# One list of steps per engine in a four-layer attention kernel, in place of one common list

### What does this kernel compute?

```python
def _attention(x, w_qkv, w_out, b_out):
    q, k, v = jnp.split(x @ w_qkv, 3, axis=-1)
    ...
    q = _rotary(q)
    k = _rotary(k)
    attn = jax.nn.softmax(jnp.einsum('bhid,bhjd->bhij', q, k) * scale, axis=-1)
    out = jnp.einsum('bhij,bhjd->bhid', attn, v)
    ...
    return out @ w_out + b_out
for i in range(DEPTH):
    x_s = _attention(_layernorm(x, ...), spatial weights)
    x_t = _attention(_layernorm(x + x_s, ...), temporal weights)
    x = _layernorm(x_s + x_t, ln_f_g[i], ln_f_b[i]) + x
```

### Which lines change?

The common list is replaced by one list for each engine (ORDERS for the layers, TAIL for the steps behind them). In ORDERS a word is the step, the kind, the half and the group; "-" is the layer before, "+" the next one. The use of the banks is counted along each engine's own list, TensorE's first. The steps of the tail stand where they stood, up to notation. "values" on TensorE gets waits of its own for the normalised input. VectorE's one-time filling of the value tiles moves from the first "turn" to the first "project".

```diff
--- before.py
+++ after.py
@@ -86,70 +86,92 @@
 S, T, C, F, E = "s", "t", "c", "f", "e"
 
 
-def layer_steps(n):
-    p, m = n - 1, n + 1
-    order = [
-        ("bias", n, S, 0, 0), ("head", p, T, 1, 0), ("score", n, S, 0, 0), ("mix", p, T, 1, 0),
-        ("soft", n, S, 0, 0), ("rest", n, S, 0, 0), ("divide", p, T, 1, 0), ("divide", p, T, 1, 1),
-        ("out", p, T, 1, 0), ("stats", p, F, 1, 0), ("head", n, S, 0, 0), ("score", n, S, 0, 1),
-        ("soft", n, S, 0, 1), ("mix", n, S, 0, 0), ("rest", n, S, 0, 1), ("divide", n, S, 0, 0),
-        ("final", p, F, 1, 0), ("stats", n, S, 1, 0), ("head", n, S, 0, 1), ("mix", n, S, 0, 1),
-        ("divide", n, S, 0, 1), ("normal", n, S, 1, 0), ("out", n, S, 0, 0), ("bias", n, S, 1, 0),
-        ("stats", n, T, 0, 0), ("normal", n, T, 0, 0), ("turn", n, S, 1, 0), ("project", n, S, 1, 0),
-        ("turn", n, T, 0, 0), ("project", n, T, 0, 0), ("part", n, S, 1, 0), ("values", n, S, 1, 0),
-        ("values", n, T, 0, 0), ("score", n, S, 1, 0), ("soft", n, S, 1, 0), ("rest", n, S, 1, 0),
-        ("head", n, S, 1, 0), ("part", n, T, 0, 0), ("score", n, S, 1, 1), ("soft", n, S, 1, 1),
-        ("mix", n, S, 1, 0), ("rest", n, S, 1, 1), ("divide", n, S, 1, 0), ("head", n, S, 1, 1),
-        ("score", n, T, 0, 0), ("mix", n, S, 1, 1), ("soft", n, T, 0, 0), ("rest", n, T, 0, 0),
-        ("divide", n, S, 1, 1), ("out", n, S, 1, 0), ("stats", n, T, 1, 0), ("bias", n, F, 0, 0),
-        ("normal", n, T, 1, 0), ("head", n, T, 0, 0), ("mix", n, T, 0, 0), ("divide", n, T, 0, 0),
-        ("divide", n, T, 0, 1), ("turn", n, T, 1, 0), ("bias", n, F, 1, 0), ("project", n, T, 1, 0),
-        ("out", n, T, 0, 0), ("stats", n, F, 0, 0), ("part", n, T, 1, 0), ("final", n, F, 0, 0),
-        ("stats", m, S, 0, 0), ("values", n, T, 1, 0), ("score", n, T, 1, 0), ("soft", n, T, 1, 0),
-        ("normal", m, S, 0, 0), ("turn", m, S, 0, 0), ("rest", n, T, 1, 0), ("project", m, S, 0, 0),
-        ("part", m, S, 0, 0), ("values", m, S, 0, 0),
-    ]
-    if n == DEPTH - 1:
-        at = order.index(("final", n, F, 0, 0)) + 1
-        order.insert(at, ("stats", n, E, 0, 0))
-        at = order.index(("soft", n, T, 1, 0)) + 1
-        order[at:at] = [("normal", n, E, 0, 0), ("turn", n, E, 0, 0)]
-    return [step for step in order if 0 <= step[1] < DEPTH]
-def all_steps():
+TAKES = {
+    "PE": ("turn", "values", "project", "score", "head", "mix", "out", "logits", "place", "tick"),
+    "DVE": ("stats", "normal", "final", "project", "soft", "rest", "divide", "out", "rank", "place", "origin", "tick", "merge"),
+    "ACT": ("turn", "values", "part", "soft", "rest", "head", "mix", "out", "rank", "tick"),
+    "POOL": ("stats", "project", "bias", "send", "tick"),
+}
+ORDERS = {
+    "PE": """
+        score.s00 head.t10- mix.t10- score.s01 out.t10- head.s00 mix.s00 head.s01 mix.s01 out.s00 turn.s10
+        project.s10 values.s10 turn.t00 project.t00 values.t00 score.s10 score.s11 head.s10 mix.s10 head.s11
+        score.t00 mix.s11 out.s10 head.t00 mix.t00 turn.t10 project.t10 out.t00 score.t10 values.t10 turn.s00+
+        project.s00+ values.s00+ turn.e00
+    """,
+    "DVE": """
+        soft.s00 rest.s00 divide.t10- divide.t11- soft.s01 rest.s01 out.t10- stats.f10- divide.s00 final.f10-
+        stats.s10 divide.s01 normal.s10 out.s00 stats.t00 normal.t00 project.s10 project.t00 soft.s10 rest.s10
+        soft.s11 rest.s11 divide.s10 soft.t00 divide.s11 rest.t00 out.s10 stats.t10 normal.t10 divide.t00
+        divide.t01 project.t10 out.t00 stats.f00 final.f00 stats.s00+ stats.e00 normal.e00 soft.t10 normal.s00+
+        rest.t10 project.s00+
+    """,
+    "ACT": """
+        head.t10- soft.s00 mix.t10- out.t10- rest.s00 head.s00 soft.s01 mix.s00 head.s01 rest.s01 mix.s01
+        out.s00 turn.s10 turn.t00 values.s10 part.s10 part.t00 values.t00 soft.s10 rest.s10 head.s10 soft.s11
+        mix.s10 head.s11 rest.s11 mix.s11 soft.t00 out.s10 rest.t00 head.t00 mix.t00 turn.t10 out.t00 part.t10
+        values.t10 turn.e00 turn.s00+ soft.t10 values.s00+ part.s00+ rest.t10
+    """,
+    "POOL": """
+        bias.s00 stats.f10- bias.s10 stats.s10 stats.t00 project.s10 project.t00 bias.f00 stats.t10 project.t10
+        bias.f10 stats.f00 stats.e00 stats.s00+ project.s00+
+    """,
+}
...
+def key_of(word, n):
+    step, what = word.rstrip("+-").split(".")
+    return step, n + word.count("+") - word.count("-"), what[0], int(what[1]), int(what[2])
+def layer_steps(n, engine):
+    keys = [key_of(word, n) for word in ORDERS[engine].split()]
+    return [key for key in keys if 0 <= key[1] < DEPTH and (key[2] != E or key[1] == DEPTH - 1)]
+def tail_steps(engine):
     last = DEPTH - 1
+    placed = {i: [] for i in range(TICKS + 1)}
+    for entry in TAIL[engine].split():
+        word, tick = entry.split("@")
+        key = key_of(word, last)
+        placed[int(tick)] += [key[:4] + (c,) for c in range(HC)] if key[0] == "send" else [key]
+    return [key for i in range(TICKS + 1) for key in placed[i] + [("tick", last, E, 0, i)][:TICKS - i]]
+def all_steps(engine):
     first_steps = [
         ("stats", 0, C, 0, 0), ("stats", 0, C, 1, 0), ("normal", 0, C, 0, 0), ("stats", 0, S, 0, 0),
         ("normal", 0, S, 0, 0), ("turn", 0, S, 0, 0), ("normal", 0, C, 1, 0), ("project", 0, S, 0, 0),
         ("part", 0, S, 0, 0), ("values", 0, S, 0, 0),
     ]
...
+    return [key for key in first_steps if key[0] in TAKES[engine]] + [
+        key for n in range(DEPTH) for key in layer_steps(n, engine)] + tail_steps(engine)
 
 
 USES = {"project": (4, 0, 0, 0), "values": (0, 0, 0, 2), "score": (0, 1, 0, 0), "turn": (0, 0, 2, 0),
@@ -174,20 +196,31 @@
 
 
 def numbered():
-    used, seen, out = [0, 0, 0, 0], {}, {}
-    for key in all_steps():
-        step, kind = key[0], key[2]
-        out[key] = Step(key, seen.get(step, 0), used)
-        seen[step] = seen.get(step, 0) + 1
-        takes = (0, 0, 2, 2 if kind == S else 4) if step == "mix" else USES.get(step, (0, 0, 0, 0))
-        if step == "tick":
-            takes = (0, 0, int(group_of(key[4]) is not None), int(key[4] > 0))
-        used = [a + b for a, b in zip(used, takes)]
+    out = {}
+    for engine in ("PE", "DVE", "ACT", "POOL"):
+        used, seen = [0, 0, 0, 0], {}
+        for key in all_steps(engine):
+            step, kind = key[0], key[2]
+            if key in out:
+                continue
+            out[key] = Step(key, seen.get(step, 0), used)
+            seen[step] = seen.get(step, 0) + 1
+            takes = (0, 0, 2, 2 if kind == S else 4) if step == "mix" else USES.get(step, (0, 0, 0, 0))
+            if step == "tick":
+                takes = (0, 0, int(group_of(key[4]) is not None), int(key[4] > 0))
+            used = [a + b for a, b in zip(used, takes)]
     return out
 
 
 STEPS = numbered()
-PLAN = list(STEPS.values())
+def plan(engine):
+    return [STEPS[key] for key in all_steps(engine)]
 BRANCH = {S: SPATIAL, T: TEMPORAL}
 
 
@@ -422,7 +455,7 @@
             nc.gpsimd.memset(v_s[:, :, :, :], 0.0).then_inc(ready, 1)
             nc.gpsimd.memset(v_t[:, :, :, :], 0.0).then_inc(ready, 1)
             pool.wait_ge(ready, 1)
-            for q in PLAN:
+            for q in plan("POOL"):
                 if q.step == "stats":
                     pool.wait_ge(var_ready, q.nth + 1)
                     nc.gpsimd.tensor_tensor(rstd[:, q.nth % 4, :], veps[:, q.nth % 4, :], mhalf[:, :],
@@ -480,7 +513,7 @@
         @block.scalar
         def _(act):
             act.wait_ge(loaded, 16 * 9)
-            for q in PLAN:
+            for q in plan("ACT"):
                 if q.step == "turn":
                     if q.kind == T:
                         act.wait_ge(wt_loaded, 16 * (q.layer + 1))
@@ -595,7 +628,7 @@
                     wait_read(pe, small_free, u - 2)
                 return small[:, u % 2, :]
 
-            for q in PLAN:
+            for q in plan("PE"):
                 br = BRANCH.get(q.kind)
                 w = ws if q.kind == S else wt
                 n = br.block if br else 0
@@ -610,6 +643,10 @@
                         else:
                             turned([x_nrm[:, c, :] for c in range(c0, c0 + 4)], q.turns + t)
                 elif q.step == "values":
+                    turn_step = STEPS["turn", q.layer, q.kind, q.half, 0]
+                    for t in range(2):
+                        wait_read(pe, turn_free, turn_step.turns + t)
                     for t in range(2):
                         bank = small_bank(q.smalls + t)
                         for v in range(8):
@@ -820,7 +857,7 @@
                     nc.vector.bn_stats(stats[:, c, :], src[:, half * HC + c, :]).then_inc(stat_done, 1)
                 return done + 4
 
-            for q in PLAN:
+            for q in plan("DVE"):
                 if q.step == "stats":
                     if q.kind == C:
                         dve.wait_ge(x_loaded[q.half], 16)
@@ -887,16 +924,16 @@
```

(29 more changed lines are left out.)

### What did one profiled run look like?

How to read it: one execution, slowest core, us unless ns; L and a number is a source line. 1 busy time by engine, 2 the same in 40 slices (tenths; PEclk the granted TensorE clock), 3 DMA queues, 4 the chain that set the end, 5 groups by cost and what they waited for, 6 DMA issues and landing times.

```text
span 786.7 us, 20584 instructions
## 1 busy us (share of the span) xinstructions
PE 513.5 (65%) x8574; PEld 411.1 (52%) x8574; DVE 521.2 (66%) x1438; ACT 285.7 (36%) x436; POOL 250.4 (32%) x197
## 2 busy tenths in 40 slices
PE   1677865567768566676776667768556358719993
PEld 0363654356457443553664356357345147719993
DVE  6789667868985798599667868985796064202222
ACT  0444632443264244345533353274143023203330
POOL 5425023140440334125022231330341611654542
PEclk9899788688987787889778688977785566959997
DMA  3000034000000100000000000000000431427663
GB/s 108 1 2 2 2 130 164 3 2 15 1 2 2 29 2 2 16 1 1 2 28 2 3 1 16 0 2 2 1 2 8 129 107 47 126 61 233 203 191 100
DMA packets 22718, 34.49 MB, mean 44 GB/s; under 512 B 3266, under 2 KB 12612, under 8 KB 22564
## 3 DMA queue, kind: packets, MB, share of 16 engines
q1 hardware_dynamic: 20132, 28.00, 12.0%
q0 software_dynamic: 2496, 5.18, 1.9%
HBM read 26.95 MB, written 9.33 MB: 46 GB/s over the span
## 4 chain that ended last, share of the span: by engine, by line
DVE 32%; issue 31%; PE 19%; POOL 7%; another core or an unknown queue 5%; ACT 3%; DMA 2%; SPq 0%; POOLq 0%; DVEq 0%; ACTq 0%
DVE rope L914 6%; DVE rope L904 5%; DVE x_nrm L868 5%; PE small L798 5%; PE score L786 4%; POOL rstd L428 4%; DVE stats L820 3%; PE turn L590 3%; PE score L641 2%; PE small L696 2%; DVE rope L915 2%; POOL x_bias L458 1%; DVE x_res L885 1%; DVE mv L839 1%
## 5 line engine op out<-in xcount | busy, mean ns | idle before, releaser
L428 POOL TENSOR_TENSOR rstd<-veps,mhalf 128x8 f32<-128x8 f32 x28 | 46.4, 1658 | 304.5 <-DVE veps L843 304.5
L540 ACT ACTIVATE probT<-turn 128x512 f32<-128x512 f32 x96 | 54.2, 595 | 94.8 <-PE turn L590 94.1
L590 PE MATMUL turn<-ident,prob 128*128 128x128 f32 x384 | 70.8, 345 | 18.1 <-ACT prob L534 18.1
L439 POOL TENSOR_TENSOR kR<-rope,rope 128x512 f32<-128x512 f32 x32 | 43.8, 1369 | 118.1 <-DVE rope L904 118.1
L933 DVE TENSOR_REDUCE top<-score 128x16 f32<-128x1024 f32 (+1 forms) x48 | 58.5, 1219 | 31.6 <-PE score L666 31.5
L696 PE MATMUL small<-v_t,probT 128*32 128x68 f32 x1024 | 37.2, 288 | 63.3 <-DVE o_nrm L950 21.7
L1060 DVE TENSOR_SCALAR y_sb<-small,gate 128x128 f32<-128x128 f32 x46 | 15.8, 350 | 91.9 <-PE small L798 55.4
L534 ACT ACTIVATE prob<-prob 128x1024 f32<-128x1024 f32 x48 | 49.8, 1053 | 68.3 <-DVE prob L935 68.3
L666 PE MATMUL score<-kE,qT 32*32 32x64 f32 (+1 forms) x3072 | 60.4, 267 | 20.8 <-issue 10.6
L590 PEld LDWEIGHTS turn<-ident,prob 128*128 128x128 f32 x384 | 57.0, 178 | 22.0 <-ACT prob L534 19.3
L666 PEld LDWEIGHTS score<-kE,qT 32*32 32x32 f32 (+1 forms) x3072 | 51.3, 127 | 32.7 <-issue 23.4
(11 more groups left out here) (113 smaller groups left out, 1036.7 us busy)
## 6 DMA issues: line engine op xcount, KB each, us to landing
w_now<-in_w SPq DMA_DIRECT2D x46, 256.0 KB
dispatched<-in_slots_init SPq DMA_DIRECT2D x2, 1518.0 KB, 12.6
slots<-dispatched SPq DMA_DIRECT2D x6, 396.0 KB, 4.7
w_all<-in_w SPq DMA_DIRECT2D x1, 2048.0 KB, 18.9
pairs<-answers SPq DMA_DIRECT2D x8, 256.0 KB, 3.6
ws<-in_w_s SPq DMA_DIRECT2D x4, 257.0 KB, 2.7
wt<-in_w_t SPq DMA_DIRECT2D x4, 257.0 KB, 2.7
x_in<-in_x SPq DMA_DIRECT2D x2, 512.0 KB, 4.6
```

The costliest lines, as they stand in the source:

```text
L428: nc.gpsimd.tensor_tensor(rstd[:, q.nth % 4, :], veps[:, q.nth % 4, :], mhalf[:, :], ALU.pow).then_inc(rstd_ready, 1)
L540: nc.scalar.activation(probT[:, q.nth % 2, 2 * k:2 * k + 2, 2 * h:2 * h + 2, :].rearrange("p k g n -> p k (g n)"), turn[:, u % 2, :].rearr ...
L590: last = nc.tensor.transpose(turn[:, u % 2, j * P:(j + 1) * P], src, ident[:, :])
```

### How fast was the old version?

| | |
|---|---|
| median time | 789.72 us |
| the profiled execution | 789.48 us, span 786.7 us |
| busy, VectorE (DVE) | 521.2 us (66%) |
| busy, TensorE (PE) | 513.5 us (65%) |
| busy, ScalarE (ACT) | 285.7 us (36%) |
| busy, GpSimd (POOL) | 250.4 us (32%) |
| stretch 236 to 392 us, one layer: VectorE / TensorE busy | 122.06 / 107.74 us of 156.00 |
| granted TensorE clock in that stretch | 0.80 |

### What was expected?

VectorE was taken to hold the layers' time, busy about 122 of 156 us. Terms 6.1 + 1.8 - 1.2 = 6.7 us a layer, 26 over four, cut to 22 of 789.7: 768 us, range 757 to 781.

### What happened to the run time?

Faster: a run takes 4.0% less time than it did.

The changed kernel takes 757.23 us (median of 8 runs, 754.57 to 760.02) where the kernel before takes 789.34 us beside it: a ratio of 0.9595 with a 95% interval of 0.9574 to 0.9615, some 32 us faster. Measured a second time, beside a median of 787.83 us for the kernel before, the ratio was 0.9609 (0.958 to 0.9637). The profiled execution of the changed kernel took 762.98 us, near 6 us above its median, so its trace shows a little less gain than the times do.

What follows compares the result with a forecast made beforehand.

Steps and rivals of the forecast that it cites:

- the place of the bias passes on GpSimd: Normalisations on VectorE: bias passes beside two of them slow them; moving the passes returns nearly all of 2.0 + 4.1 us a layer.
- the scores and softmax of spatial group 1 ahead of the output projection: VectorE's 3.10 us wait for the output projection: softmax work goes ahead of it, counted as 1.5 to 2 us.
- the loss charged to the scores ahead of the transposes: Spatial half 1: VectorE's 2.70 us wait shrinks about 0.7 us, mixing comes some 2 us later, net loss about 1.2 us.
- The discount for the last layer and the expert stage: The last layer's end and unchanged expert stage keep some of the 26 us, leaving 22 us saved.
- the wait at the first divide would stay in effect: VectorE's 4.45 us wait ahead of the projection's wait stays: first scores are delayed, mixing ends at nearly the same time.

### Why was the prediction right in its cause and short in its size?

The prediction was 768 us (757 to 781), 22 us faster; measured were 757.23 us and 32 us, inside the range by a quarter of a microsecond.

**The main cause is the place of the bias passes on GpSimd.** In the kernel before, bias passes of 2.35 us ran beside two of the four normalisations of each layer, and stretched them from 2.14 to 4.16 and 6.21 us (in the first layer the smaller one only to 3.39 us). With only GpSimd's order changed, every instruction of these normalisations took at most 0.35 us instead of up to 2.37 us, and the kernel took 764.88 us against 785.09 us. With only that order undone in the changed kernel it took 776.65 us, 22 to 23 us more by ratio, with 6.21 and 4.15 us back in the trace. So 20 to 23 of about 31 to 32 us. The prediction had 6.1 us a layer from this, 24.4 us in four, and that term was nearly right: VectorE's busy time fell by 24.1 us in the changed kernel and by 23.5 us with the bias order alone, which took 20.2 us less time, so some 3 us were lost again in waits there. Two kinds of work that were found not to mind the passes are those they were moved beside: the maximum over scores took 1.22 us and the statistics 1.64 us with a bias pass running, as without.

The Trainium skill bears on this in the page SBUF — State Buffer, section Who interferes with whom: VectorE and GpSimd share one pair of ports, tensor_scalar can run in a mode that takes it, and then whichever issued first makes the other block fully for the whole instruction. The trace agrees with the block: a bias pass of 2.36 us started at 198.42 us and a normalisation instruction of 2.37 us at 198.50 us, where the same instruction otherwise takes 0.34 us. That these instructions run in that mode, no run here shows by itself. The page also says that a VectorE instruction with at most one SBUF input, outside those modes, does not contend, and that agrees with the unchanged 1.22 us of the maximum over scores.

**The second cause is the scores and softmax of spatial group 1 ahead of the output projection.** The prediction gave it 1.5 to 2 us a layer, 7 us in all. This term was sized too small. With that move alone undone the kernel took 765.67 us against 785.09 us before, 11 to 12 us more by ratio than the changed kernel; with it added to the bias order the ratio went from 0.9747 to 0.9585, 12 to 13 us. In the trace with the two moves VectorE's 3.10 us wait at the projection is gone, and the stretch from the divide of temporal half 1 to the next spatial output sum is 2.5 us a layer shorter than with the bias order alone (27.7 against 25.2 us); in the changed kernel it is mostly some 3 us shorter than with the move undone. There are only three such places, not four. The first layer has no earlier projection to wait for, but its second scores came sooner as well: VectorE's wait there fell from 4.99 to 2.19 us, and its first spatial output sum came 2.0 us sooner. Three times 2.5 and 2.0 us make 9.5 us; the rest of what the times show was not placed. The expert stage, the same in all runs, took 206.4 to 210.2 us from trace to trace, so a rest of this size cannot be placed from one trace each.

**The step of the prediction that failed is the loss charged to the scores ahead of the transposes.** The prediction took 1.2 us a layer off for this move, because the mixing would come later, and priced it as if ScalarE's list had stayed. With the transposes ahead again in the changed kernel it became 0.7 to 0.8% slower, not faster, and VectorE's wait for the second scores rose from 2.19 to 4.37 us. The traces suggest why: ScalarE's new list puts the copies of the temporal keys, which wait for GpSimd, ahead of those of the temporal values, so the values end after VectorE has the input of the exponential ready, 1.7 us late, where before they ended 2.0 us early. The lateness itself did come: the second scores' wait shrank by 0.5 us (0.7 forecast), the divide behind them waited 1.3 to 2.4 us instead of 0.3 us, and the stretch from the spatial output sum of half 0 to that of half 1 grew from 53.9 to 56.0 us on average (55.4 us in the second trace of the changed kernel, 54.6 us with the two main moves in the old orders). But with this move undone that stretch grew further, to 56.9 us. So the new orders around this move, and not the move, carry that loss; which of them, ScalarE's list being the likeliest, was not run alone. The whole change shows no gain over its two main moves: the bias order and the scores ahead of the projection, put alone into the kernel before, took 755.22 us (0.9585) beside 757.66 us (0.9609) for the whole change, with intervals that overlap. Each of the remaining moves by itself in the old orders was not run.

**The discount for the last layer and the expert stage, 4 us, was not needed.** The normalisations of the last layer were slowed like the others and came back like the others: its stretch from the spatial output sum to the first temporal divide went from 11.9 to 8.3 us. Without the discount and without the forecast loss the sum would have been near 32 us, but that it would meet the measured gain is partly luck: the bias term was a little too large (24 us against 20 to 23) and the projection term too small (7 us against 11 to 13).

That the wait at the first divide would stay in effect, since the first scores come later by what the divide waits less, was right: from the softmax of temporal half 1 to that divide it is 26.2 us before and 26.0 us after.

### What carries over to other kernels?

Look at the maximum of an instruction group, not only at its mean: where a VectorE instruction sometimes takes as long as a whole GpSimd instruction, move the GpSimd work beside VectorE work that is seen not to mind it. Price a reorder of one engine's list with the other engines' new lists, not with the old waits. When a change has many moves, two of them can be all of it.

### What did the runs show of the hardware that was not expected?

The same 64 score matmuls of spatial half 1 took 1.6 us in every layer of the kernel before and 2.9 us in every layer of the changed one. The timeline of TensorE before, then in the second run of the changed kernel:

```profile
372.93 1.62 PE L666 MATMUL score<-kE,qT 32*64 32x128 f32 x64 [2.17 <-POOL kR L439]
```

```profile
217.29 2.92 PE L704 MATMUL score<-kE,qT 32*64 32x128 f32 x64 [6.09 <-POOL kR L473]
```

The busy times in these stretches (stretch, length, PE, PEld, DVE, ACT, POOL, then the granted clock, DMA share and GB/s), again before and then changed:

```profile
372.90:374.50 1.60, 1.57 (x64) 1.40 (x64) 0.85 (x2) 1.57 (x3) 1.08 (x1) 1.00 0.04 10
```

```profile
217.30:220.20 2.90, 2.90 (x64) 2.50 (x64) 1.28 (x2) 2.85 (x5) 2.41 (x2) 0.50 0.02 6
```

Here the granted clock was 1.00 (2.4 GHz) after 2.17 us without work, and 0.50 (1.2 GHz) after 6.09 us: the value products come earlier on TensorE in the changed kernel and no longer break up that wait. But the short wait does not keep the clock up by itself. With the two moves alone TensorE has its old order there and waits the same 2.17 us; the matmuls took 1.62 us in the first layer, 2.15 us in the second and 2.92 us in the last two:

```profile
352.70 2.92 PE L704 MATMUL score<-kE,qT 32*64 32x128 f32 x64 [2.17 <-POOL kR L473]
```

```profile
352.70:355.60 2.90, 2.90 (x64) 2.52 (x64) 1.28 (x2) 1.64 (x3) 2.40 (x2) 0.50 0.02 6
```

So after the wait of about 6 us the clock was down each time, after the one of 2.2 us sometimes, and the same matmuls can cost 1.3 us more for it. The Trainium skill, page TensorE: Matmul & The Clock Gate, section Part 1: The HAM clock gate, has the same two levels, 1.2 and 2.4 GHz; the durations here, 2.92 and 1.62 us, differ by a factor of 1.8.

The clock also makes equal layers unequal. With bias passes alone, the stretch from the temporal softmax to the spatial output sum held the same work in each layer:

```profile
97.20:110.90 13.70, 11.59 (x221) 10.27 (x220) 6.12 (x8) 4.28 (x6) 0.00 (x0) 0.63 0.01 2
240.70:252.30 11.60, 9.36 (x221) 7.99 (x220) 6.12 (x8) 4.17 (x6) 0.00 (x0) 0.85 0.02 4
```

2.1 us lie between a granted clock of 0.63 and of 0.85, more than some of the moves studied here are worth, so one layer of one trace cannot size them.
